# Bank assignment, load order and instruction order around two stages of an eight-core transformer kernel

### What is the reference?

```python
xn = layernorm(x)
# branch s: linear attention over channels
n  = layernorm(xn) * ln_g + ln_b
v, gate = split(silu(n @ W_hidden + b_hidden))       # 2 x 2048
qk = silu(n @ W_qk + b_qk)                           # 2048
q, k = qk*gamma0 + beta0, qk*gamma1 + beta1
attn = softmax(q.T @ k / 2048)
s  = (v * attn.sum(-1) * gate) @ W_out + b_out + xn
# branch g: two layers of this
def layer(x):
    h = shift_token(x)
    q, k, v = split(h @ wqkv)                        # 8 heads of 64
    q, k = rotary(l2norm(q)*qs, l2norm(k)*ks)
    x = x + local_attention(q, k, v) @ wo            # windows of 512, look back one
    h = layernorm(shift_token(x)) * lg + lb
    a, g = split(h @ w1 + b1)                        # 2 x 2730
    return x + (a * gelu(g)) @ w2 + b2
out = x + s * silu(layer1(layer0(xn)))
```

### What does the change do?

- Layer 1's q and k products of tiles 13 and 15 go to banks 0 and 1, and 2 and 3. They wait for VectorE's addition of W2's products of tiles 14 and 15, and no longer for the tile before them; tile 14 waits for tile 12 alone, since it shares its banks.
- The load of layer 1's W_O, asked for by GpSimd after W2's last product, is asked for at the start of layer 1's attention, after the last transposes of q and k.
- In stage 1, gamma's product of tile t stands behind the statistics of tile t + 2 in VectorE's list.
- ScalarE begins with one Silu of one element, which loads its table.

```diff
@@ plan_stage1
         for t in range(NT):
-            dve += [(a[t], "stats", t), (a[t] + 8.5, "gain", t)]
+            dve += [(a[t], "stats", t), (a[t] + 11.5, "gain", t)]
@@ act_stage1
+        e.wait_ge(S("ones_set"), 1)
+        e.activation(self.FX[0:1, 0, 0:1], self.MH[0:1, 0:1], AF.Silu)
@@ pool_att, layer 1
             for s in range(2):
                 e.wait_ge(S(f"xb_st{s}"), 384)
                 e.wait_ge(S(f"tq{s}"), 256)
+            self.load_wo(e, 1)
@@ pe_mid
-            if q >= 1:
-                e.wait_ge(S("qn_made"), n)
+            if q in (13, 15):
+                e.wait_ge(S("x2_add"), 15 if q == 13 else 16)
+            elif q >= 1:
+                e.wait_ge(S("qn_made"), n if q < 13 else n - 1)
             for j in range(2):
                 for k in range(DT):
-                    i = e.matmul(self.P[:, 4 + j, :], self.HT5[q % 3][:, k, :],
+                    i = e.matmul(self.P[:, self.qk_bank(q) + j, :], self.HT5[q % 3][:, k, :],
@@
+    def qk_bank(self, q):
+        return {13: 0, 15: 2}.get(q, 4)
@@ dve_mid
-                self.dve_qn(e, 16 + q, q, 4, self.QN5)
+                self.dve_qn(e, 16 + q, q, self.qk_bank(q), self.QN5)
@@ act_mid
-                e.activation(self.SQ5[:], self.P[:, 4:6, :].rearrange(
+                b = self.qk_bank(q)
+                e.activation(self.SQ5[:], self.P[:, b:b + 2, :].rearrange(
@@ pool_mid
-        e.wait_ge(S("x2_mm"), 16)
-        self.load_wo(e, 1)
```

### Where does the old version spend its time?

The page is one execution under the profiler, slowest core; times in us unless marked ns, Lnnn a source line. Parts: engine busy times, 40 slices in busy tenths (PEclk is TensorE's granted clock), DMA queues, the critical chain, the costliest instruction groups (busy, mean ns, idle before and its releaser), DMA issues.

```text
span 2269.5 us, 29209 instructions; the slowest of 8 cores (2255.3 to 2269.5 us)
## 1 busy us (share of the span) xinstructions
PE 2028.1 (89%) x9744; PEld 877.1 (39%) x9744; DVE 916.9 (40%) x1529; ACT 710.7 (31%) x1259; POOL 453.7 (20%) x739
## 2 busy tenths in 40 slices
PE   4999999999999887779999999995556799999998
PEld 1333444444443333234444444441222344444443
DVE  3413457922222476632222223445677432222334
ACT  2321124333333465532121211113554421212212
POOL 3312400010000022224110131100133341100453
PEclk9999999999999999889999999996677799999999
DMA  8643804573305698876741445553999748520464
GB/s 161 124 56 51 218 20 60 90 93 38 39 10 114 139 211 194 173 162 105 109 66 24 96 132 123 116 112 59 174 189 205 173 96 118 75 33 10 176 222 176
DMA packets 409833, 257.76 MB, mean 114 GB/s; under 512 B 291092, under 2 KB 369174, under 8 KB 409688
## 3 DMA queue, kind: packets, MB, share of 16 engines
q1 hardware_dynamic: 321864, 183.78, 34.1%
q0 software_dynamic: 87824, 72.12, 21.7%
HBM read 199.75 MB, written 50.34 MB: 110 GB/s over the span
## 4 chain that ended last, share of the span: by engine, by line
PE 74%; DMA 9%; issue 5%; DVE 4%; ACT 3%; POOL 2%; SPq 2%; DVEq 0%; ACTq 0%; POOLq 0%
PE P L1454 24%; PE P L1563 14%; PE P L950 10%; DMA PT<-PB 6%; PE P L660 5%; PE P L633 4%; PE P L1141 4%; PE P L1587 3%; PE P L845 2%; DMA NTT<-NB 2%; PE P L857 1%; ACT Y L1269 1%; ACT PB L1230 1%; DVE AM L1172 1%; SPq L1287 1%
## 5 line engine op out<-in xcount | busy, mean ns | idle before, releaser
L1454 PE MATMUL P<-NTT,W 128*128 128x512 bf16 x2752 | 600.3, 381 | 6.7 <-POOL NTT L1327 4.0
L1454 PEld LDWEIGHTS P<-NTT,W 128*128 128x128 bf16 x2752 | 269.6, 98 | 334.6 <-issue 14.0
L1563 PE MATMUL P<-W,PR 128*128 128x512 bf16 (+1 forms) x1408 | 318.1, 380 | 0.0
L1488 DVE SCALAR_TENSOR_TENSOR PR<-P,CF,GE 128x512 bf16<-128x512 f32 (+1 forms) x176 | 131.7, 750 | 449.4 <-ACT GE L1471 441.7
L1471 ACT ACTIVATE GE<-P,CF 128x512 bf16<-128x512 f32 x168 | 115.5, 689 | 446.1 <-PE P L1454 446.1
L1230 ACT ACTIVATE PB<-P,AM 128x640 bf16<-128x640 f32 (+4 forms) x256 | 183.9, 724 | 196.4 <-DVE ARZ L1180 101.2
L950 PE MATMUL P<-NTT,WH 128*128 128x512 bf16 x1024 | 221.2, 379 | 0.8 <-ACT V L877 0.8
L1172 DVE TENSOR_REDUCE AM<-P 128x2 f32<-128x1280 f32 (+4 forms) x128 | 168.9, 1320 | 130.5 <-PE P L1051 69.9
L1563 PEld LDWEIGHTS P<-W,PR 128*128 128x128 bf16 (+1 forms) x1408 | 133.3, 98 | 185.3 <-issue 38.4
L950 PEld LDWEIGHTS P<-NTT,WH 128*128 128x128 bf16 x1024 | 100.1, 98 | 121.9 <-issue 1.3
L1327 POOL TENSOR_SCALAR NTT<-NTT,CF 128x128 bf16<-128x128 bf16 x256 | 113.2, 455 | 164.3 <-DMA NTT<-Y 164.3
(11 more groups left out here) (161 smaller groups left out, 2157.3 us busy)
## 6 DMA issues: line engine op xcount, KB each, us to landing
W<-w1ag POOLq DMA_DIRECT2D x42, 512.0 KB, 8.0
X<-x SPq DMA_DIRECT2D x32, 512.0 KB, 6.2
XR<-XE SPq DMA_DIRECT2D x32, 512.0 KB, 3.5
XG<-XR SPq DMA_DIRECT2D x32, 512.0 KB, 4.6
W<-w2p POOLq DMA_DIRECT2D x22, 512.0 KB, 8.2
X<-x POOLq DMA_DIRECT2D x16, 512.0 KB, 4.6
WH<-whs POOLq DMA_DIRECT2D x16, 512.0 KB, 6.1
SD<-SO SPq DMA_DIRECT2D x32, 256.0 KB, 2.5
```

The costliest lines, as they stand in the source:

```text
L1454: i = e.matmul(self.P[:, p + j, :], self.W1[m % 7][:, k, j * 128:(j + 1) * 128], self.NTT[:, k, c * 512:(c + 1) * 512], start=(k == 0), st ...
L1488: e.scalar_tensor_tensor(self.PR[c][r, m, :], self.P[r, p, :], self.CF[r, col:col + 1], self.GE[n % 4][r, :], op0=ALU.add, op1=ALU.mult).t ...
L1563: i = e.matmul(self.P[:, b0 + hh, :], self.PR[t // 4][r, m, (t % 4) * 128:(t % 4 + 1) * 128], self.W2[m // 2][r, m % 2, hh * 512:(hh + 1) ...
```

### How long did it take before?

| | us |
|---|---|
| time before, median of 3 | 2282.97 |
| lowest and highest | 2282.24, 2302.26 |
| profiled execution, its own time | 2271.03 |
| its span on the slowest core | 2269.5 |
| TensorE busy in the span | 2028.1 (89%) |
| first load of ScalarE's table, at 11.19 | 1.28 |
| TensorE's first product starts at | 20.07 |
| last product of W2 in layer 0 ends at | 1518.6 |
| layer 1's attention starts at | 1558.26 |

### What was predicted before the run?

The prediction took TensorE to sit idle in two stretches, with VectorE alone setting the pace of layer 1's last tiles after the change. Its sum was 2283 - 8 - 8 = 2267 us, range 2256 to 2278.

### Did it help?

Faster: a run takes 0.59% less time than it did.

The changed kernel takes 2269.39 us (median of 4 runs, lowest 2268.89); the kernel before takes 2282.83 us. The ratio is 0.9941, with a 95% interval of 0.9919 to 0.9964: some 13 us, between 8 and 18. Every ratio here compares only runs in which no die's cores ran clearly longer at a lower clock; in a later set those of the kernel before took 2273.95 to 2298.57 us.

The account below looks back on a forecast made before the run.

Parts of the forecast that it names:

- The tail of layer 1's q and k products: Layer 1's last q and k tiles: 5.9 us a tile instead of some 10.2, so attention can start 13 us earlier.
- W_O's later load: Start of layer 1's attention: the load, 10.6 us to land, gives back an estimated 5 us, which leaves 8.
- Stage 1: Stage 1, TensorE's waits for tiles and for a copy by ScalarE: 8 us taken of some 12.
- its third wait: Stage 1, third piece of TensorE's waits for tiles: 5.4 us that should mostly go.
- the one for a copy by ScalarE: Stage 1, TensorE's wait for ScalarE's copy: 5.4 us that should mostly go.
- a danger that the prediction named: Stage 1: the next weight load, asked for earlier, delays a later transpose; 8 us taken of some 12.
- tile 1's: Stage 1, second piece of TensorE's waits: ends when a transpose lands behind a weight load, which stays.
- The early table load: Stage 1, TensorE's wait before its first product (20.1 us): loses at most the 1.3 us of the table load.

### Why was the prediction right in its sum and wrong in one of its terms?

The sum was 2267 us and the kernel takes 2269.39. Its three terms fared differently.

**The tail of layer 1's q and k products: right, and the main cause of the gain.** The prediction said that each of the last tiles waited for the one pair of banks, some 10.2 us a tile (so it was on the slowest core; on the others the first of the three cost 8.5 us, as the clock was still up), and that with tiles 13 and 15 in the idle banks of W2 VectorE's 5.9 us a tile would set the pace, so that attention starts 13 us earlier. VectorE's reductions now follow each other every 5.7 to 6.0 us, and the stretch from the last W2 product to the start of attention fell from 38.6 to 26.8 us in the mean of the cores. With only the banks put back it was 38.4 us, and the kernel took 1.0035 times (0.9998 to 1.0072) the time of the kernel before: nothing of the gain was left. As an estimate, 1.7 us of clock for each of two tiles (16 products took 5.3 us and take 3.6) are 3.4 of the 11.8 us; the prediction did not speak of the clock. The 13 us were read from the slowest core, whose tail was 40.1 us, while the other seven had 38.2 to 38.4; for them the gain is 11.6.

**W_O's later load: a cost seen, a gain missed.** The prediction gave 5 us back, because the load would delay the first transposes of attention's probabilities. They were delayed, by less: the first 16 steps take 39.0 us in place of 36.1, and 35.7 with the load asked for early. The waits of ScalarE in the first 20 us of layer 1's attention show it, after the change and before:

```profile
ACT PB L1233 <- DMA PT<-PB: 6.2, 2, 3.1
```

```profile
ACT PB L1230 <- DMA PT<-PB: 1.7, 1, 1.7
```

What the prediction left out is what the move is worth ahead of attention, since the load "used to collide with a store that nobody needed soon". That was so while each tile waited for the one before: VectorE's rotation of tile 13 came 19.7 us after the last W2 product. It writes a buffer that the transpose of tile 11 reads, and that transpose, which stands behind the store, had been asked for 14.1 us after that product and was in. With the banks freed the rotation is due after 15.2 us. Asked for early, the load makes the store land after 11.0 us in place of 2.2, VectorE waits 2.5 to 4.7 us for that transpose, and the stretch before attention takes 30.1 us in place of 26.8. So the move pays 3.3 us before attention and costs about as much in it: 65.8 us for both stretches either way. The banks without the move shorten the tail by 8.5 us (38.6 to 30.1), and the move alone, without the banks, by nothing (38.4), while it still makes the first 16 steps 39.2 us long.

**Stage 1: wrong.** The prediction took 8 us from TensorE's waits, on the ground that its third wait, which is for tile 3 (5.4 us), and the one for a copy by ScalarE (5.4 us) would mostly go. With stage 1 put back as it was the kernel took 2269.59 us, the same as the changed one, and stage 1 ended at 202.9 us in place of 202.8, so the term was about 0 and not 8. The step that failed was the sizing of a danger that the prediction named: that the next weight load would be asked for earlier and delay a later transpose. It delayed the transpose that TensorE needed next. GpSimd asks for the third quarter of W_qk after the scales of tile 4. With the statistics running further ahead this came at 36.40 us in place of 41.30, and so ahead of the transpose of tile 3 (36.87) and no longer behind it (38.82). These are the slowest cores; on all eight the load was 2.5 to 2.8 us behind that transpose before, and 0.1 to 0.5 us ahead of it after. That transpose then took some 13 us to land in place of 3, and TensorE's wait for tile 3 grew from 4.4 to 5.9 us on the eight cores to 10.5 to 15.2. Before, the load had held back the transpose of tile 4 instead (asked for at 42.51, landed after 11.5 us), and TensorE had work enough not to wait for it. Means of the eight cores, before and after:

| TensorE's wait for | before, us | after, us |
|---|---|---|
| tile 0, its first product | 20.0 | 21.1 |
| tile 1 | 6.7 | 4.9 |
| tile 3 | 5.2 | 12.6 |
| a copy by ScalarE, later | 3.9 | none |

ScalarE's wait went, as forecast, and tile 1's, which the prediction had left as it was, lost 1.8 us; tile 3's grew by 7.4 and the first by 1.0. When the third and fourth quarter of W_qk were asked for one tile later, tile 3's wait was 4.9 us and stage 1 ended at 195.2 us in place of 202.8. That is about the gain that the prediction had counted on, in stage 1; the time of the whole kernel did not show it clear of the noise.

The Trainium skill, "DMA: Bandwidth & Descriptors", section "Queues, rings and completion order", says that each DMA engine goes round the queues that have work, a packet at a time. The traces agree in so far as the transpose of tile 3, asked for 0.5 us behind the weight load, landed 0.5 us after it, at 50.1 and 49.6 us, where it took 3 us ahead of the load: most of it must have moved beside the load and not after it. It was slowed all the same, to about the load's own 13.2 us.

**The early table load: no gain in the traces.** The table was loaded at 3.42 us in place of 11.19 and the first transpose was asked for at 12.87 in place of 13.81, yet gamma's first product started at 19.03 in place of 18.05; the means of the eight cores are 19.0 after, 18.0 before, and 18.6 with stage 1 put back as it was. The earlier transpose took longer to land beside the loads of x and W_qk that were under way; that these held it back is a reading of the traces, as no run took the table's load alone. The prediction allowed it at most its 1.28 us. The Trainium skill, "ScalarE: Activation LUTs", section "What ACT_TABLE_LOAD costs", has about 1283 ns for such a load; both traces show 1.28 us.

That the sum came out near the measured time is in part luck: one term was 8 us too large, W_O's cost in attention was 2 us too large the other way, and the tail's gain was 13 us on one core and 11.6 on the others. The tail and the first 16 steps give 8.9 us, and all stages together 5.2 us between the two profiled executions, against the measured 13 (8 to 18). The stretch between stage 1 and the tail took 1311.3 to 1319.0 us, in the mean of the cores, in six kernels that have the same code there; how much of the rest is this noise stays open.

### What carries over to other kernels?

When the last tiles of a pipeline have no other work between them, look for buffers that the ended stage has left idle: two more pairs of banks let TensorE run ahead here, took 8.5 to 10.2 us a tile down to 5.8, and kept its clock up as well. When an engine is made to run ahead, list the transfers that it asks for as it goes: an earlier request for a large load is a gain only as long as no small transfer on the critical path is asked for just after it. And a load that is moved away from one collision must be priced at the place where it lands, for both places as they are after the rest of the change.

### What was not expected of the hardware?

- A small transfer beside a large load can take about as long as the load. Two stores of 128 KB took 11.0 us to land beside W_O's load (12.9 us) and 2.2 us without it; the transpose of tile 3 took 13 us beside the weight load (13.2 us), where it took 3 ahead of it. It need not: another transpose, asked for 0.15 us behind such a load of 14.1 us, took 6.6. The DMA engines were full then (the packets' times add up to a DMA share of 1.18 from 40 to 50 us in the changed kernel).
- With an idle time of 3.2 us ahead of each tile TensorE was granted 0.84 of its clock. On seven of the eight cores the products after the first such idle time still took 3.61 us, and those after the second and third 5.2 to 5.3; without the idle times all took 3.62. So a wait between tiles cost more than its own length: 1.7 us more for most tiles here. Why the slowest core had 5.30 us from the first one on stays open.
- Equal code does not end stage 1 at the same time in two executions: 201.5 and 202.9 us in the mean of the cores, and 197.5 to 205.8 among the cores of one. The 1300 us after it differ by up to 7.7 us in that mean. A difference of that size is to be read only from a stretch that is short and the same on all cores, as the tail (26.7 to 26.8) is, or from the one wait that makes it.
